# A graph attention layer and an expert mixture on one core: a rearranged prologue and a shorter lead

## The chip, the cores and the metric

The kernel runs on one core of a Trainium2 chip. The core has TensorE (PE, products and transposes, results in the eight banks of PSUM), VectorE (DVE), ScalarE (ACT), GpSimd (POOL) and SyncE (SP, which only issues DMAs here). Each engine works through its own queue in order; semaphores tie the queues together. The metric is the time of one execution in microseconds of the device.

## What is computed

There are 6250 nodes with 256 features, 100000 edges (src, dst) sorted by dst, and eight experts.

```python
q = Xe @ W_dis.T * 0.25                      # Xe = layernorm(x), 16 columns
E = jnp.sum(q[src] * q[dst], axis=-1)
aij, rij = relu(E), relu(-E)
A_sum, R_sum = segment_sum(aij, dst), segment_sum(rij, dst)
XeA_sum = segment_sum(Xe[src] * aij[:, None], dst)
x = x + (XeA_sum + Xe * R_sum[:, None]) / (A_sum + R_sum + 0.01)[:, None]
f = layernorm(x);  w = softmax(f @ Wr + br)
h = relu(bn(f @ W1[e] + b1[e]));  h = relu(bn(h @ W2[e] + b2[e]))
x = x + sum over e of w[:, e] * (h @ Wo[e] + bo[e])
```

## The kernel before

The nodes are 49 blocks of 128 rows. The program has two stages with a barrier between them.

**Prologue** (first `Block`, lines 117 to 631). x is loaded in chunks of eight blocks (`CHUNK`, `load_x`), six full ones and one block. VectorE makes the statistics of a chunk (`statistics`, L464 to L470), ScalarE the root (L337), VectorE the inverse (`inverse`), ScalarE normalises in place (L357). Blocks go on in pairs (`PAIRS`): TensorE transposes a pair (`turn`, L411) into one of two banks, ScalarE copies it out (`turned`, L343), TensorE multiplies by the 16 columns of W_dis (`score`, L422). ScalarE writes q beside the normalised rows and once more for splitting (`scores`, L349, L350), and GpSimd stores rows with q to a table in DRAM, `xn_table` (L309). There are four buffers for x chunks (`xnq`), so a fifth and sixth load wait for the store of the first and second (L236). In the same stage the edges are turned into a list of work: 439 pairs of (tile of 256 edges, block of dst), padded to 440 steps, four steps to a batch, 110 batches, from the highest block down. `npair`, `pref`, the selection (`sels` on VectorE, L394 on TensorE) and the chain L529 to L548 on VectorE make it; it is stored (L263 to L268) and read back. The weights of the experts are kept in two parts, a high one that stays in SBUF (`wh`) and a low one in DRAM (`wl_rows`). Of 24 weights `HW` = 12 are split here: the raw weight lies in `acc`, ScalarE casts it (L367), VectorE subtracts (L555), SyncE stores (L260). At the end VectorE zeroes that part of `acc` (L583) and splits q into three bf16 parts (`split_q`). `many` and `tiles` are a general path for lists of edges that don't fit the plan; it is skipped if the limits by group (`due`, `limit`) hold.

**Main stage** (second `Block`). For a batch k GpSimd issues eight indirect DMAs that fetch 128 rows of `xn_table` each into `rows` (L810, a ring of four batches: batch k waits for the products of batch k - 4). TensorE gets q of the destinations from a one-hot product (`q_of_destinations`, L826), VectorE makes E and its two parts (`weights`, L1119 to L1124), ScalarE scales the rows (`message`, L987), TensorE sums them by a one-hot product (`messages`, L836) and VectorE adds to `acc` (`add`, L1145). The expert part goes in 17 groups of three blocks (the first and last of two) from the highest block down; group by group and expert by expert, one `slot` each, written out by hand as a software pipeline: slot n has layer 1 of expert n, layer 2 of n - 1, layer 3 of n - 2 (L841 to L843, L885 to L887) and, while there are any, batch `LEAD` + n. `LEAD` = 6 batches run before slot 0, and with them the splitting of the other twelve weights (`high_w_`, `low_w_`). So slots 0 to 103 carry a batch and slots 104 to 137 don't. The front of group g (`residual` in four stages, `deviation`, `norm`, two `turn`s and copies `turned`, `logits`, `softmax_1`, `exps`, `softmax_2`, `turn_gates`, `gates`, `split_gates`, `split_x`) runs in the eight slots of the group before, at slots e = 1 to 7 of it; that of group 0 is spread over lead batches 3 to 5. `biases` follow at e = 1 of the group itself.

## Time and profile before

| | |
|---|---|
| median of 3 executions | 1494.38 us (1493.23 to 1494.99) |
| profiled execution | 1493.84 us, its span 1492.2 us |
| PE busy | 1385.4 us, 93% of the span |
| DVE, ACT, POOL busy | 1170.8, 1087.7, 878.0 us |
| mean granted clock of PE | 0.954 of full speed |
| indirect DMAs | 880, 0.946 us median each |
| moved by DMA | 308.34 MB, 207 GB/s |

The span runs from the first to the last instruction of the profiled execution; the time contains a little more. A timeline row gives start, time taken, engine, line of the kernel, operation, tiles and count; what stands in brackets is the idle time of the engine before it and what ended it. A row with a count merges instructions that follow one another. Times in rows of products include a part in which the next has already begun. A granted clock of 1.00 stands for 2.4 GHz, 0.50 for 1.2 GHz.

### The profile page before, as it was taken

The numbers are of one execution on the slowest core, as the hardware profiler recorded it, in microseconds if no ns is written. First come the engines' busy times: TensorE is split into PE (matmuls) and PEld (weight loads), VectorE is DVE, ScalarE is ACT, GpSimd is POOL, SyncE is SP. The second block draws the span as 40 slices with busy tenths as digits, with TensorE's granted clock in tenths as the row PEclk, the third lists the DMA queues.
The fourth block names the chain that finished last, engine by engine and source line by source line (L and its number), as shares of the span: only waits on it lengthen the run. The fifth ranks groups of instructions, "written<-read, shape, count | busy, mean of one in ns | idle before, by whom it ended". The sixth has DMA issues, their size and how long they took to land.

```text
span 1492.2 us, 29495 instructions
## 1 busy us (share of the span) xinstructions
PE 1385.4 (93%) x8986; PEld 1303.2 (87%) x8986; DVE 1170.8 (78%) x3200; ACT 1087.7 (73%) x2221; POOL 878.0 (59%) x917
## 2 busy tenths in 40 slices
PE   4843679999999999999999999999999999999998
PEld 4842468899999999999999999999999999999997
DVE  6552777788888888898888898888888898766664
ACT  5622467777777877787777877887777878777776
POOL 1007777777777777777777777777777774000000
PEclk9656689999999999999999999999999999999999
DMA  7645786777677677677767777777677775444444
GB/s 238 206 152 171 221 250 213 239 216 226 209 220 241 209 243 232 216 235 220 223 211 229 226 220 234 226 223 234 215 219 221 233 225 178 123 150 125 132 133 132
DMA packets 172850, 308.34 MB, mean 207 GB/s; under 512 B 40890, under 2 KB 73462, under 8 KB 172694
## 3 DMA queue, kind: packets, MB, share of 16 engines
q1 hardware_dynamic: 128774, 176.99, 36.8%
q0 software_dynamic: 43920, 129.43, 29.0%
q8 instruction: 78, 1.28, 0.3%
q14 instruction: 78, 0.64, 0.1%
HBM read 285.68 MB, written 20.64 MB: 205 GB/s over the span
## 4 chain that ended last, share of the span: by engine, by line
PE 80%; DVE 4%; issue 3%; POOL 3%; ACT 2%; DMA 1%; DVEq 0%; ACTq 0%; POOLq 0%
PE bank L836 23%; PE bank L841 11%; PE bank L842 11%; PE bank L843 11%; PE bank L885 6%; PE bank L886 6%; PE bank L887 6%; POOL rows L810 3%; PE bank L826 1%; PE bank L905 1%; PE bank L898 1%; ACT h_f L1004 1%; DVE acc L1145 1%; DMA rows<-xn_table,step 1%; DVE xg L1182 0%
## 5 line engine op out<-in xcount | busy, mean ns | idle before, releaser
L810 POOL DMA_INDIRECT rows<-xn_table,step x880 | 868.2, 987 | 268.3 <-issue 259.4
L1004 ACT ACTIVATE h_f<-bank,bn_c,bn_s 128x384 f32<-128x384 f32 (+1 forms) x544 | 355.9, 654 | 193.2 <-PE bank L843 191.0
L987 ACT ACTIVATE rows<-rows 128x256 f32<-128x256 f32 x880 | 377.2, 497 | 95.1 <-DVE rows L1124 93.9
L836 PE MATMUL bank<-rows,hot 128*128 128x258 f32 x1760 | 436.5, 393 | 9.6 <-issue 9.5
L836 PEld LDWEIGHTS bank<-rows,hot 128*128 128x128 f32 x1760 | 340.0, 196 | 53.0 <-issue 11.3
L885 PE MATMUL bank<-wh,h_hi 128*128 128x256 f32 x784 | 244.8, 312 | 3.5 <-issue 3.5
L1227 DVE TENSOR_TENSOR h_lo<-h_f,h_hi 128x384 fp32r<-128x384 f32 (+1 forms) x272 | 145.2, 543 | 124.7 <-ACT h_hi L1019 122.8
L886 PE MATMUL bank<-wh,h_lo 128*128 128x256 f32 x784 | 220.2, 281 | 0.0
L887 PE MATMUL bank<-wl,h_hi 128*128 128x256 f32 x784 | 219.0, 279 | 0.0
L1145 DVE TENSOR_TENSOR acc<-acc,bank 128x258 f32 x440 | 183.2, 416 | 7.5 <-PE bank L836 6.2
L1130 DVE TENSOR_TENSOR hot<-iota,step 128x256 f32<-128x256 f32 x440 | 184.0, 419 | 0.0
L1222 DVE TENSOR_TENSOR h_lo<-h_f,h_hi 128x384 fp32r<-128x384 f32 (+1 forms) x272 | 142.0, 542 | 52.0 <-ACT h_hi L1013 39.6
L841 PE MATMUL bank<-h_hi,wh 128*128 128x384 f32 (+1 forms) x544 | 181.4, 333 | 1.5 <-ACT h_f L1004 1.2
L841 PE MATMUL bank<-xh,wh 128*128 128x384 f32 (+1 forms) x544 | 180.4, 332 | 0.0
L842 PE MATMUL bank<-xl,wh 128*128 128x384 f32 (+1 forms) x544 | 179.9, 331 | 0.0
L843 PE MATMUL bank<-h_hi,wl 128*128 128x384 f32 (+1 forms) x544 | 179.8, 331 | 0.0
L842 PE MATMUL bank<-h_lo,wh 128*128 128x384 f32 (+1 forms) x544 | 179.6, 330 | 0.0
L843 PE MATMUL bank<-xh,wl 128*128 128x384 f32 (+1 forms) x544 | 179.6, 330 | 0.0
L1244 DVE SCALAR_TENSOR_TENSOR acc<-bank,gate,acc 128x256 f32<-128x256 f32 x392 | 165.6, 477 | 17.6 <-PE bank L887 16.0
L885 PEld LDWEIGHTS bank<-wh,h_hi 128*128 128x128 f32 x784 | 147.7, 188 | 8.6 <-issue 6.0
L1019 ACT CAST h_hi<-h_f 128x384 fp32r<-128x384 f32 (+1 forms) x272 | 136.0, 500 | 25.1 <-ACT h_f L1004 2.2
L1013 ACT CAST h_hi<-h_f 128x384 fp32r<-128x384 f32 (+1 forms) x272 | 135.9, 500 | 24.9 <-ACT h_f L1004 1.5
(174 smaller groups left out, 1892.8 us busy)
## 6 DMA issues: line engine op xcount, KB each, us to landing
wl<-wl_rows SPq DMA_DIRECT2D x408, 256.0 KB, 3.9
hot_t<-dst_rows SPq DMA_DIRECT2D x110, 256.0 KB
rows<-xn_table,step POOLq DMA_INDIRECT x880
xn_table<-xnq POOLq DMA_DIRECT2D x6, 1088.0 KB, 5.9
xnq<-in_x SPq DMA_DIRECT2D x6, 1024.0 KB, 7.4
xt_f<-xn_table SPq DMA_DIRECT2D x15, 384.0 KB
xg<-in_x SPq DMA_DIRECT2D x15, 384.0 KB
out<-acc SPq DMA_DIRECT2D x15, 384.0 KB
```

What stands on the lines that cost most here:

```text
L810: pool.indirect_dma_start(out=rows[:, r, s, :], out_offset=None, in_=table_ap, in_offset=bass.IndirectOffsetOnAxis(ap=step[:, r, s:s + 1], ...
L836: mm = M(prod[s % 2][:, 0:MW], hot[:, s, h, :], rows[:, k % RING, s * H + h, 0:MW], start=(h == 0), stop=(h == H - 1))
L841: M(out_, a, hi, start=first, stop=False)
L842: M(out_, a, lo, start=False, stop=False)
L843: return M(out_, b, hi, start=False, stop=last)
L885: M(to(j), hi, wh[:, 2 * NE + e, rhs], start=(k == 0 and j % 2 == 0), stop=False, skip_group_check=True)
L886: M(to(j), lo, wh[:, 2 * NE + e, rhs], start=False, stop=False, skip_group_check=True)
L887: mm = M(to(j), hi, wl[:, 2, e % 2, rhs], start=False, stop=(k == KC - 1), skip_group_check=True)
L987: A(rows[:, r, s, 0:D], rows[:, r, s, 0:D], ACT.Copy, scale=rows[:, r, s, D:D + 1]).then_inc(msg_ready, 1)
L1004: A(h_f[:, m, 0:T], zed[m][:, 0:T], ACT.Relu, bias=bn_c[:, layer, 2 * e + m:2 * e + m + 1], scale=bn_s[:, layer, 2 * e + m:2 * e + m + 1]) ...
L1130: V.tensor_tensor(hot[:, s], iota[:].unsqueeze(1).broadcast_to([P, H, P]), step_dst[:, k % RING, SUB + s * H:SUB + (s + 1) * H].unsqueeze( ...
L1145: V.tensor_tensor(a, a, prod[s % 2][:, 0:MW], ALU.add).then_inc(added, 1)
```

## The change

In the prologue:
- x has a place for every block: four chunks in `rows`, which now belongs to both stages, the rest in the last part of `acc` (`x_end`). No load of x waits. The last chunks are 4, 4 and 1 blocks.
- The load of x comes first on SyncE, the edges after the parameters. The shifted edges `src_r` and `dst_r` are made by GpSimd instead of VectorE.
- TensorE issues eight products of ones at the start, and two products of 512 columns ahead of each pair's turn from pair 1 on, except for pairs 15 to 18, with which the four parts of the selection go now.
- ScalarE stores the table chunks instead of GpSimd and writes q once. GpSimd splits 15 weights instead of ScalarE and VectorE splitting 12; the low part is written over the raw weight in `acc` and stored from there.
- VectorE's order: statistics and inverse of chunks 0 and 1 ahead of the edges, the rest spread between; q is split in two parts, the zeroing of `acc` is shared by ScalarE and VectorE after the stores.
- GpSimd gathers batch 0 before the barrier.

In the main stage `LEAD` is 3, nine weights are split there, three per lead batch, and the front of each group is moved about two slots later. Group 0's front stands behind the third batch in one piece.

The diff, cut to its core ("..." marks what is left out):

```diff
-    LEAD = 6
-    LC = 8
-    CHUNK = [LC] * (NB // LC) + [NB % LC]
+    LEAD = 3
+
+    LC, XB = 8, 4
+    CHUNK = [LC] * (NB // LC - 1) + [LC // 2, LC // 2, 1]
...
-        return LEAD - 2 if g == 0 else LEAD + NE * (g - 1) + 2
+        return LEAD if g == 0 else LEAD + NE * (g - 1) + 4
...
+        rows = sb(top, "rows", [P, RING, SUB, ROW], F32)
...
+        def gather_batch(pool, k):
+            r = k % RING
+            pool.wait_ge(step_in[r], 16 * (k // RING + 1))
+            for s in range(SUB):
+                pool.indirect_dma_start(out=rows[:, r, s, :], out_offset=None, in_=table_ap,
+                                        in_offset=bass.IndirectOffsetOnAxis(ap=step[:, r, s:s + 1], axis=0)).then_inc(gathered[r], 16)
...
             def chunk_of(c):
-                return xnq_t[:] if CHUNK[c] == 1 else xnq[:, c % XB]
+                return rows[:, c] if c < XB else x_end[:, FIRST[c] - XB * LC:FIRST[c] - XB * LC + CHUNK[c]]
...
+                load_x(0)
+                sp.dma_start(wd_in[:], w_dis).then_inc(wd_here, 16)
...
+                for c in range(1, CH):
+                    load_x(c)
...
+                store_low(0, HW // 3 * 2)
                 sp.wait_ge(evac, 1)
...
+                store_low(HW // 3 * 2, HW)
...
+                pool.wait_ge(edges_in, 96)
+                nc.gpsimd.tensor_scalar(src_r[:], src_i[:], -float(MID), None, ALU.add).then_inc(edges_f, 1)
+                nc.gpsimd.tensor_scalar(dst_r[:], dst_i[:], -float(MID), None, ALU.add).then_inc(edges_f, 1)
+
+                for u in range(HW):
+                    w = wh[:, u % 3 * NE + u // 3, :]
+                    pool.wait_ge(raw_in_a[u], 16)
+                    nc.gpsimd.tensor_copy(w, raw_a[u]).then_inc(high_a, 1)
+                    pool.wait_ge(high_a, u + 1)
+                    nc.gpsimd.tensor_tensor(raw_a[u].bitcast(F32R), raw_a[u], w.bitcast(F32), ALU.subtract).then_inc(low_a, 1)
...
                 tiles(pool, body)
 
+
+                pool.wait_ge(q_split, 1)
+                gather_batch(pool, 0)
...
-                    if i == 4:
+                    if i == 4 and c < XB:
                         deviations(c + 1)
+                    if i == 6 and c == XB:
+                        for n in range(XB + 1, CH):
+                            deviations(n)
+                        act.wait_ge(bn_var, 1)
+                        A(bn_d[:], bn_v[:], ACT.Sqrt).then_inc(bn_sd, 1)
+                    if scored is not None:
+                        store_table(scored)
+                        scored = None
+                    if i == 2 and c >= 1:
+                        scores(c - 1)
+                        scored = c - 1
                     if u >= 1:
...
+                for n in range(8):
+                    nc.tensor.matmul(bank[3][:], ones[:], ones[:, 0:1].broadcast_to([P, 512]), start=True, stop=True)
...
+                    if WARM <= u and not SEL <= u < SEL + TC:
+
+                        for _ in range(2):
+                            nc.tensor.matmul(bank[5 + u % 2][:], src_r[:, 0, 0:P], src_r[:, 0:2, :].rearrange("p c e -> p (c e)"), start=True, stop=True)
...
+                    if SEL <= u < SEL + TC:
+                        selection(u - SEL)
...
+                statistics(0)
+                inverse(0)
+                dve.wait_ge(wd_turned, 1)
...
+                for c in range(0, TC, 2):
+                    dve.wait_ge(rowt_done, c + 2)
+                    V.tensor_copy(rows_sb[:, c:c + 2, :], bank[c // 2][:].rearrange("p (c e) -> p c e", e=TE)).then_inc(rowt_copied, 1)
+                dve.wait_ge(q_copied, CH)
+                split_q(slice(XB * LC, NB), x_end[:, :, D:ROW], 2)
+
+                dve.wait_ge(low_out_a, 16 * HW)
+                V.memset(acc[:, ZERO_AT:X_AT], 0.0)
+                for c in range(XB, CH):
+                    dve.wait_ge(table_out[c], 16)
+                link(V.memset(acc[:, X_AT:], 0.0))
...
                 for k in range(LEAD):
-                    messages(k, 0)
-                    messages(k, 1)
-                    q_of_destinations(k + 2)
-                    messages(k, 2)
-                    messages(k, 3)
-                    if k == LEAD - 2:
+                    for s in range(SB):
+                        messages(k, s)
+                    if k == LEAD - 1:
                         turn(0, 0)
                         turn(0, 1)
-                    if k == LEAD - 1:
                         logits(0)
-                        turn_gates(0)
+                    q_of_destinations(k + 2)
...
-                    if g is not None and e == 5:
-                        turn(g, 1)
-                    if slot < NE * NG and e == 1:
+                    if g is not None and e == 6:
+                        turn(g, 0)
+                    if g is not None and e == 7:
+                        logits(g)
+                    if slot < NE * NG and e == 2:
                         biases(slot // NE, 0)
                     if k is None and two:
...
-                    if g is not None and e == 4:
-                        turn(g, 0)
-                    if g is not None and e == 5:
-                        logits(g)
-                    if g is not None and e == 7:
-                        turn_gates(g)
-                    if slot < NE * NG and e == 1 and SIZE[slot // NE] > 2:
+                    if g is not None and e == 6:
+                        turn(g, 1)
+                    if slot < NE * NG and e == 0:
+                        turn_gates(slot // NE)
+                    if slot < NE * NG and e == 2 and SIZE[slot // NE] > 2:
                         biases(slot // NE, 1)
                     if three_:
                         layer_3(*three_, 1)
...
-                        for u in range(k * PER + s, min((k + 1) * PER, NW), 4):
-                            low_w_(u)
-                    if k == LEAD - 3:
+                        for n, u in enumerate(PART[k]):
+                            if n * SB // len(PART[k]) == s:
+                                low_w_(u)
+                    one_hot_t(k + 2)
+                    if k == LEAD - 1:
                         for stage in range(4):
                             residual(0, stage)
-                    if k == LEAD - 2:
                         norm(0)
-                    if k == LEAD - 1:
-                        split_x(0)
-                        softmax_1(0)
-                        softmax_2(0)
-                        split_gates(0)
+                    weights(k + 1)
+                split_x(0)
+                softmax_1(0)
...
+                    if slot < NE * NG and e == 0:
+                        softmax_2(slot // NE)
+                    if slot < NE * NG and e == 1:
                         split_gates(slot // NE)
-                    if slot < NE * NG and e == 1:
+                    if slot < NE * NG and e == 2:
                         biased(slot // NE, 0)
                     if g is not None:
-                        if e == 2:
+                        if e == 4:
                             residual(g, 1)
-                        if e == 3:
+                        if e == 5:
                             residual(g, 3)
-                        if e == 4:
-                            norm(g)
-                        if e == 6:
-                            softmax_1(g)
                         if e == 7:
-                            softmax_2(g)
                             split_x(g)
                     if two:
                         low_2(*two, 0)
@@ -1324,12 +1351,16 @@
                         one_hot(k + 1, 2)
                         add(k, 3, block_at)
                         one_hot(k + 1, 3)
-                    if slot < NE * NG and e == 1 and SIZE[slot // NE] > 2:
+                    if slot < NE * NG and e == 2 and SIZE[slot // NE] > 2:
                         biased(slot // NE, 1)
-                    if g is not None and e == 1:
+                    if g is not None and e == 3:
                         residual(g, 0)
-                    if g is not None and e == 2:
+                    if g is not None and e == 4:
                         residual(g, 2)
+                    if g is not None and e == 5:
+                        norm(g)
+                    if g is not None and e == 7:
+                        softmax_1(g)
```

## Rows read from the trace of the kernel before

**Rows 1.** GpSimd's timeline: start us, us taken, engine, line, operation, tiles, count, [idle before, releaser]
```profile
115.19 1.18 POOL L810 DMA_INDIRECT rows<-xn_table,step  x1 [0.46 <-issue]
...
125.86 0.95 POOL L810 DMA_INDIRECT rows<-xn_table,step  x1 [0.30 <-issue]
...
1250.22 0.95 POOL L810 DMA_INDIRECT rows<-xn_table,step  x1 [0.30 <-issue]
```

**Rows 2.** VectorE's timeline where it takes up the rows of batch 109
```profile
1260.29 0.55 DVE L1119 TENSOR_TENSOR qq<-bank,rows 128x384 f32<-128x384 f32 x1
```

**Rows 3.** busy us by stretch: length, PE, PEld, DVE, ACT, POOL, clock, DMA share, GB/s
```profile
500.00:1250.00 750.00, 749.76 (x4968) 709.47 (x4967) 650.41 (x1765) 594.43 (x1215) 573.18 (x581) 1.00 0.72 226
1280.00:1485.00 205.00, 201.68 (x1393) 195.82 (x1392) 131.68 (x328) 151.94 (x280) 0.00 (x0) 1.00 0.47 139
```

**Rows 4.** TensorE's timeline, the logits products of slots 29, 101, 109 and 117
```profile
506.09 1.49 PE L905 MATMUL bank<-wr_sb,xt_f 128*128 128x8 f32 x12
...
1256.41 1.48 PE L905 MATMUL bank<-wr_sb,xt_f 128*128 128x8 f32 x12
...
1317.81 1.40 PE L905 MATMUL bank<-wr_sb,xt_f 128*128 128x8 f32 x12
...
1372.86 1.40 PE L905 MATMUL bank<-wr_sb,xt_f 128*128 128x8 f32 x12
```

**Rows 5.** timelines of VectorE and GpSimd at the end of the prologue
```profile
97.21 5.18 DVE L583 MEMSET acc<- 128x6144 f32 x1 [1.35 <-ACT dst_i L350]
...
109.75 0.44 DVE L566 CAST q_parts<-dst_i 128x272 bf16<-128x272 f32 x1
...
114.42 0.31 POOL L804 MEMSET xg<- 128x256 f32 x1 [14.95 <-POOLq L117]
```

**Rows 6.** TensorE's timeline in the prologue
```profile
37.15 0.94 PE L394 MATMUL bank<-sels,src_r 128*128 128x440 f32 x2
...
50.05 1.06 PE L411 MATMUL bank<-ident,xnq 128*128 128x128 f32 x4
50.91 1.73 PE L422 MATMUL bank<-wd_t,xt 128*128 128x16 f32 x8
52.48 1.09 PE L411 MATMUL bank<-ident,xnq 128*128 128x128 f32 x4
```

**Rows 7.** timelines of SyncE and VectorE around loads of x
```profile
10.35 0.42 SPq L241 DMA_DIRECT2D xnq<-in_x  x1
...
54.62 0.38 SPq L241 DMA_DIRECT2D xnq<-in_x  x1
...
60.94 2.71 DVE L464 BATCH_NORM_STATS2 stats<-xnq 128x6 f32<-128x256 f32 x8 [6.13 <-DMA xnq<-in_x]
...
64.36 0.17 DVE L470 TENSOR_SCALAR var<-mv 128x8 f32<-128x8 f32 x1
```

**Rows 8.** TensorE alone by stretch: from:to, length, busy (count), granted clock, DMA share, GB/s
```profile
38.80:45.50 6.70, 6.08 (x51) 1.00 0.04 14
45.60:97.00 51.40, 42.77 (x204) 0.50 0.61 208
...
271.70:274.20 2.50, 0.22 (x2) 1.00 0.82 280
274.40:277.60 3.20, 2.87 (x7) 0.50 0.43 125
```

**Rows 9.** VectorE's timeline, first and last of the chain behind the selection
```profile
40.09 0.61 DVE L529 TENSOR_TENSOR below<-iota_s,bank 128x440 f32<-128x440 f32 x1 [4.61 <-PE bank L394]
...
47.44 0.80 DVE L548 TENSOR_SCALAR dclamp<-dclamp,flag 128x440 f32<-128x440 f32 x2
```

**Rows 10.** timelines of ScalarE and VectorE in the prologue
```profile
56.54 1.14 ACT L367 CAST wh<-acc 128x512 fp32r<-128x512 f32 x2
57.58 1.09 ACT L357 ACTIVATE xnq<-xnq,shift,rstd 128x256 f32<-128x256 f32 x2
...
65.13 1.29 DVE L555 TENSOR_TENSOR dst_r<-acc,wh 128x512 fp32r<-128x512 f32 x2
```

More of the change, by code:

```diff
@@ new lines, in _, with parameters, prefixes @@
+                mm.then_inc(wd_turned, 1)
+                def parameters():
+                    pe.wait_ge(par_here, 16 * 10)
+                    for n in range(10):
+                        mm = nc.tensor.transpose(bank[1][:, n * 2 * NE:(n + 1) * 2 * NE], par_in[:, n, :], ident[0:2 * NE, 0:2 * NE])
+                    mm.then_inc(part_done, 1)
+                def prefixes():
+                    pe.wait_ge(n_ready, 1)
+                    nc.tensor.matmul(bank[2][:, 0:TC], tri[:], npair[:], start=True, stop=True)
+                    nc.tensor.matmul(bank[2][:, TC:2 * TC], ones[:], npair[:], start=True, stop=True).then_inc(pref_done, 1)
@@ L522, in _ @@
                                            op0=ALU.is_ge, op1=ALU.mult).then_inc(sel_ready, 1)
-                statistics(2)
-                inverse(2)
+                statistics(4)
+                inverse(4)
+                for c in range(XB + 1, CH):
+                    statistics(c)
+                for c in range(XB + 1, CH):
+                    inverse(c)
                 dve.wait_ge(sel_used, TC)
@@ L777, in _ @@
                     load_step(k + RING)
[L778 removed]
+                    for u in PART[k]:
                         for v in range(KC * u, KC * (u + 1)):
@@ L804, in _ @@
                 nc.gpsimd.memset(xg[:, 1, :], 0.0).then_inc(tail_zero, 1)
[L805 to L807 removed]
+                for k in range(1, NBATCH):
                     after(pool, product, (k - RING + 1) * SB)
[L809 to L811 removed]
+                    gather_batch(pool, k)
             @block.tensor
@@ L1073, in _ @@
                         high_1(*one, 0)
+                    if one:
                         relu(0, *one, 1, mm_1, relu_1)
                         high_1(*one, 1)
+                    if slot < NE * NG and e == 0:
+                        exps(slot // NE)
                     some(0, 2)
-                    if g is not None and e == 5:
-                        turned(g, 1)
+                    if g is not None and e == 6:
+                        turned(g, 0)
                     some(2, 4)
@@ L1082, in _ @@
                         high_2(*two, 0)
-                    if g is not None and e == 3:
+                    if g is not None and e == 5:
                         deviation(g)
@@ L1088, in _ @@
                     some(4, 8)
-                    if g is not None and e == 4:
-                        turned(g, 0)
                     if g is not None and e == 6:
-                        exps(g)
-                    if g is not None and e == 7:
-                        gates(g)
+                        turned(g, 1)
+                    if slot < NE * NG and e == 0:
+                        gates(slot // NE)
             @block.vector
```

276 lines of the change are left out of this document (115 added, 161 removed).

## The prediction

> **What bounds the kernel now.** I read the page first (table above): the span is 1492.2 us, the execution as a whole 1493.84 us (1.6 around it), the median of three runs 1494.38; I add up against 1493.84, and the median lies 0.5 above. Then GpSimd's timeline. The indirect DMAs that fetch message rows follow each other every 1.25 us, eight to a batch, from 115.19 to the last at 1250.22; from batch 1 (125.86) to the end of batch 109 that is 1125.3 us for 109 batches, 10.32 us each, with hardly a pause [rows 1]. VectorE takes up the rows of batch 109 at 1260.29, 9.1 us after they were asked for [rows 2]: TensorE is behind GpSimd by little, so the two nearly tie. From 500 to 1250 TensorE is busy 749.8 of 750 us, and from 1280 to 1485 201.7 of 205 [rows 3]. The logits products mark every eighth slot: slots 29 to 101, which carry a batch, take 750.3/72 = 10.42 us each, slots 109 to 117 without one 55.1/8 = 6.88 [rows 4]. So three stretches add up: a prologue up to the first gather, 110 batches at GpSimd's and TensorE's common pace, and a tail of batch-free slots at TensorE's. In the prologue nothing gathers. The last q comes near 98, VectorE zeroes acc from 97.21 and splits q until 110.2, the barrier lets GpSimd go at 114.42 [rows 5].
>
> **LEAD from 6 to 3.** Batch k is done in slot k - LEAD, so batch 109 moves from slot 103 to 106 and three batch-free slots fewer follow it: 3 x 6.88 = 20.6 us gone from the tail, if gathers remain back to back [rows 1, 4]. Worked from TensorE: three lead batches of 10.32 go, three slots grow by 10.42 - 6.88, in all 20.3; it agrees. What it costs: group 0's chain (residual, deviation, norm, two turns, logits, split) now stands in one piece between batch 2 and slot 0, perhaps 9 us in which TensorE does little (estimate). GpSimd doesn't wait for it, since a gather waits only for the batch four before it, and the eight slots of group 0 have two blocks instead of three, so that TensorE needs about 2/3 of 6.88 plus 3.54 = 8.1 us in them against 10.32 of gathers: 2.2 us are made good per slot, 17 in all. Taken at nothing; if that cover fails, 9 us. The weights per lead batch rise from two to three (two casts and two subtractions of 256 columns each), in gaps of ACT and VectorE: nothing. I counted the steps of the drawn indices: every group's steps end at or before the new limits (the first group at step 10 of 12, the next at 26 of 28), so the general path stays off.
>
> **The front of each group, moved two slots later.** The same instructions in another order; the next slot's gates come after slot 0 of a group instead of before. TensorE has 0.2 us of idle in 750 to lose or gain [rows 3]; each link has half a slot. Taken at nothing, bounds 0 and 16 x 1 us; what lies behind such a wait on TensorE's queue is in a rival below.
>
> **The prologue.** This is where the size is uncertain. A load of x of 1 MB was taken up 6.3 us after its issue (54.62 to 60.94) [rows 7]. Block 0's load goes first now, so its statistics start at about 7 instead of 14.4 and ScalarE starts near 11. x's second load stands behind the same parameter and edge loads as now (issued at 10.35), lands near 16, and its statistics take 3.6 us more (60.94 to 64.53) [rows 7]; ScalarE waits for them inside chunk 0 with the copies for TensorE queued behind, so TensorE stands still for some 2 to 3 us before 20. From there on x is not awaited again: every block has its buffer, and the two stalls on x loads (6.13 at 60.94 and one like it) go.
> TensorE's work per pair of blocks: a turn and a score pass repeat every 2.43 us (50.05 to 52.48), of which the turn 0.86 [rows 6]. The added two products of 512 columns: two of 440 columns took 0.94 with overlap, 0.37 each issued, so 0.43 each and 0.85 a pair. That makes 3.3 us a pair at 1.2 GHz and half at 2.4. From 19.8 on there are: turns 21.5 x 0.86, scores 23.5 x 1.57, added products 18 x 0.85, the selection 20 x 0.37, parameters and prefixes 2.3 (estimate): 18.5 + 36.9 + 15.3 + 7.4 + 2.3 = 80.4, an end at 100.2 when all is at 1.2 GHz. ScalarE needs 1.09 a pair for two normalisations and half as much for the copy [rows 10], VectorE less: TensorE sets this.
> So the granted clock decides. It stood at 2.4 GHz from 38.8 to 45.5, after the selection had run back to back, and at 1.2 from 45.6 to 97 with turns and scores alone, although TensorE was busy 42.8 of those 51.4 us; after 2.5 us with 0.22 of work it was at 1.2 too, from 274.4 to 277.6 [rows 8]. I expect it to fall in the first pauses (before 20), and added products spaced out between turns and scores not to raise it; the selection, 440 columns five at a time, raised it before and I take it that it does so again at its second part (pair 16, near 67.6), and that the added products then hold it. What is left there, 32.6 us, halves to 16.3, with 1.5 of waiting for the last deviations: q done near 85.5.
> The Trainium skill's "TensorE: Matmul & The Clock Gate" (Part 4, PE-mode transpose) says transposes do not count as the engine being busy in the same way; the row from 45.6 to 97 agrees. By it alone the added products would have to hold the clock by themselves, and the sum would rather be the 1466 below.
> Behind that: the last store of the table and its landing, 3 us (estimate), GpSimd's eight gathers of batch 0, 10.4, now ahead of the barrier: 100. VectorE at the same time: its chain from the selection took 8.15 (40.09 to 48.24) [rows 9]; it starts near 75.5; then two splits of q and the biases, 7.8 as from 102.4 to 110.2, row copies 1.3 (estimate), and zeroing of 8546 columns at 5.18/6144 us, 7.2 [rows 5]: 100. The barrier costs 4.2 as now (110.2 to 114.4) and GpSimd's first gather, now batch 1's, comes 0.8 to 1.1 later: 105.5 against 125.86, a gain of 20.4 [rows 1, 5].
> Fifteen weights are split on GpSimd (each a cast and a subtraction of 512 columns), which no row shows. ACT's cast and VectorE's subtraction take 0.57 and 0.64, together 1.21 [rows 10]. I take twice that, 2.4; bounds 1.2 and 4.8. The weights land behind x, near 28 (estimate), so the end is at 64, between 46 and 100. Behind it wait the stores, the zeroing of acc on ACT and VectorE, and GpSimd's own gather. At 2.4 all of it is hidden; at 4.8 the start of batch 1 is near 115. The DMA of step rows waits on SP behind ten of these stores, until 52: hidden by the chain that ends at 84. ACT and VectorE are rid of 12 casts and subtractions (15 us in all), not on the path since TensorE is. TensorE's wait for the shifted edges (GpSimd, near 14.5) before turn 1: inside the first pause.
> "GPSIMD Engine Reference" (section 3.1) of the Trainium skill gives tensor_tensor on this engine 1.96 times VectorE's time; no run here shows it. It would give the weight 2.3 us, and the sum would be the same.
>
> **Sum.** 1493.84 - 20.4 - 20.6 = 1452.8; I say 1453.
>
> **Rivals.**
> (a) The clock never rises in the chunk phase: q done at 100.2, batch 0 gathered by 114.7, barrier, batch 1 at 118.8: gain 7.1, in all 1493.84 - 7.1 - 20.6 = 1466. For it: 51 us at 1.2 GHz in spite of a busy engine, and pauses after which the clock fell. Against it: what the selection did.
> (b) The added products hold 2.4 GHz nearly throughout. TensorE then needs 1.65 a pair and VectorE's order binds: the edges' chain (7), four statistics of 3.6 and the masks (5) stand one behind the other (estimates but for the 3.6), so that the last statistics end near 52, q near 67, VectorE at 84 and batch 1 starts at 88.5: gain 37.4, 1436. Against it: VectorE's own lateness at pairs 2, 6 and 14 makes the very pauses in which the clock falls.
> (c) Splitting on GpSimd takes over: batch 1 starts at 43 + 15p for p us a weight; it decides from p = 4.2, and at 4.8 gives 1462, at 5.5 1473; for it, that no row has this engine on such work.
> (d) Slower: the compressed front makes TensorE wait. In slots 5 to 8 of each group norm, turn, copy, turn, copy, logits, softmax and gates pass between four engines, and behind a turn that waits stand the third layer and the next messages, which TensorE now does without a pause. 16 groups times w: from w = 41/16 = 2.6 us all is lost, at 3.2 the time is 1504. Against it: each link falls at least half a slot, 5 us, after what it needs.
> (e) No change: the prologue ends as late as now plus 20 us, the tail's gain eaten: 1493. It would take a first gather of batch 1 at 146.
>
> **How the numbers follow.** Forecast 0.40 (1446 to 1460 by itself), (a) 0.27, (b) 0.20, (c) 0.05, (d) 0.05, (e) 0.03. The range takes in (a) and the nearer half of (b): 1432 to 1471. A measurement of this kernel can tell about 0.2% from no change. Faster 0.93, within 0.2% 0.02 (part of (e)), slower 0.05.
>
> **What would show it.** Gathers of batch 1 starting at 105 with 1.25 us between gathers as before; batch 109 in slot 106; slots at 10.4 and 6.9. Clock 0.5 from about 20 to 67, then 1.0 until the q products end. If the clock is 1.0 from 20 on, (b); if 0.5 throughout, (a). If ACT's zeroing waits for low parts, (c). If TensorE shows idle at turns or gates in the steady stretch, (d). I am wrong outright if gathers lose their pace, because then the 20.6 goes too.

## The result, and the profile after

The changed kernel takes 1479.77 us (median of 5 runs, 1476.82 to 1484.92) against 1493.40 for the kernel before (5 runs, 1493.23 to 1494.99). The ratio is 0.9909, 95% interval 0.9886 to 0.9932: faster by 0.9%. The forecast was 1453, with 1432 to 1471 as its range: the sign was right, the size was not, and the time lies above the range. The profiled execution took 1481.92 us, its span 1479.9, so 29.1 us more than the sum of 1452.8.

GpSimd's timeline shows the gather of batch 0, then the first of batch 1 behind the barrier, and the last of batch 109 (columns as in [rows 1]):

```profile
96.86 1.17 POOL L127 DMA_INDIRECT rows<-xn_table,step  x1 [34.85 <-DMA step<-step_rows]
...
105.84 0.95 POOL L127 DMA_INDIRECT rows<-xn_table,step  x1 [0.30 <-issue]
120.77 0.31 POOL L849 MEMSET xg<- 128x256 f32 x1 [13.99 <-POOLq L130]
121.44 1.07 POOL L127 DMA_INDIRECT rows<-xn_table,step  x1 [0.36 <-issue]
...
1250.60 0.94 POOL L127 DMA_INDIRECT rows<-xn_table,step  x1 [0.30 <-issue]
```

VectorE takes up the rows of batch 109 here in VectorE's timeline (compare [rows 2]):

```profile
1266.07 0.55 DVE L1151 TENSOR_TENSOR qq<-bank,rows 128x384 f32<-128x384 f32 x1
```

TensorE's timeline has the logits products here. They now stand at e = 7 of a group and not at e = 5, so these rows are slots 31, 103, 111 and 119, where [rows 4] has 29, 101, 109 and 117; the distances, 72 slots with a batch and 8 without, are the same:

```profile
490.61 1.40 PE L946 MATMUL bank<-wr_sb,xt_f 128*128 128x8 f32 x12
...
1246.31 1.40 PE L946 MATMUL bank<-wr_sb,xt_f 128*128 128x8 f32 x12
...
1313.91 1.40 PE L946 MATMUL bank<-wr_sb,xt_f 128*128 128x8 f32 x12
...
1369.59 1.40 PE L946 MATMUL bank<-wr_sb,xt_f 128*128 128x8 f32 x12
```

With [rows 1, 2] beside them the 29.1 us split by subtraction. Prologue: batch 1 starts at 121.44 and not at 105.5, 15.9. Batches 1 to 109: 1251.54 - 121.44 = 1130.1 against 1125.3, 4.8. VectorE's lag behind the last gather: 14.5 against 9.1, 5.4. From there to the end: 213.8 against 231.9 - 20.6 = 211.3, 2.5. Around the span: 0.4. A slot with a batch takes 755.7/72 = 10.50 us (before 10.42), and one without 55.7/8 = 6.96 (6.88). The windows of TensorE alone say the same (length, busy, granted clock, DMA share, GB/s): it was busy 749.76 of 750 in [rows 3] and is no longer, and its clock in the prologue stood at 1.2 GHz from about 17 until near 71.

```profile
60.00:70.00 10.00, 10.00 (x44) 0.50 0.34 114
70.00:80.00 10.00, 10.00 (x69) 0.93 0.32 111
80.00:90.00 10.00, 9.42 (x73) 1.00 0.69 248
...
500.00:1250.00 750.00, 745.58 (x4930) 1.00 0.72 225
```

So there are two places to explain: what starts batch 1, and what costs 0.6 us in each group of eight slots.

**Where the prologue ends.** Four timelines belong together here. GpSimd's, with the last low part:

```profile
60.74 1.27 POOL L323 TENSOR_TENSOR acc<-acc,wh 128x512 fp32r<-128x512 f32 x1
```

SyncE's, with its DMA issues:

```profile
86.18 0.32 SPq L275 DMA_DIRECT2D step_rows<-step_all  x1
92.82 0.37 SPq L279 DMA_DIRECT2D dst_rows<-rows_sb  x1
...
94.24 1.78 SPq L283 DMA_DIRECT2D step<-step_rows  x4
96.07 3.91 SPq L253 DMA_DIRECT2D wl_rows<-acc  x5
```

ScalarE's, where it zeroes its share of acc:

```profile
107.33 3.62 ACT L402 ACTIVATE acc<-ones 128x4096 f32<-128x4096 f32 x1 [17.21 <-DMA wl_rows<-acc]
```

VectorE's, from the last split of q to the end of its zeroing:

```profile
94.46 0.44 DVE L615 CAST q_parts<-dst_i 128x272 bf16<-128x272 f32 x1
108.18 3.04 DVE L640 MEMSET acc<- 128x3584 f32 x1 [13.28 <-DMA wl_rows<-acc]
112.21 4.19 DVE L643 MEMSET acc<- 128x4962 f32 x1 [0.98 <-issue]
```

The last low part was ready on GpSimd at 62.0. Its store was the last of five issued from 96 to 100, because SP has ten stores of low parts in front of its wait for the evaluated steps (86.18) and the other five behind its wait for the turned rows (92.82). acc shares its memory with these low parts, so ScalarE stood 17.2 us and VectorE 13.3 us before they could zero it; the barrier followed at 116.4, and batch 1 at 121.44. In the same queue the reload of the step rows, for which GpSimd's first gather waits, stands behind the stores of the turned rows.

**What costs 0.6 us a group.** VectorE's timeline in slot 6 of a group, around 478:

```profile
477.81 1.06 DVE L1214 TENSOR_SCALAR xg<-acc,mv,rs 128x256 f32<-128x256 f32 x3
478.78 1.26 DVE L1276 SCALAR_TENSOR_TENSOR acc<-bank,gate,acc 128x256 f32<-128x256 f32 x3
```

TensorE's timeline behind it:

```profile
480.14 0.36 PE L926 MATMUL bank<-wh,h_hi 128*128 128x256 f32 x1 [0.28 <-issue]
```

The moved norm of the next group (L1214) now stands in front of finish (L1276), which frees the bank that TensorE's third layer (L926) writes. In the table of TensorE's waits from 280 to 1250 (in total, times, longest) it is the one entry, with twelve waits; the kernel before has no entry there:

```profile
PE bank L926 <- issue: 5.8, 12, 0.7
```

### The profile page after: what moved, and what is told of

It is laid out like the page before. It is cut to its first block, busy times and chain, and to the rows that moved or that the text cites. A ratio compares the mean times of both kernels' runs of the same rounds, so it can differ in the third digit from the quotient of the medians.

```text
span 1479.9 us, 29590 instructions
## 1 busy us (share of the span) xinstructions
PE 1393.8 (94%) x9042; PEld 1305.7 (88%) x9042; DVE 1170.3 (79%) x3185; ACT 1075.6 (73%) x2197; POOL 908.0 (61%) x942
## 4 chain that ended last, share of the span: by engine, by line
PE 78%; POOL 6%; issue 3%; DVE 3%; ACT 1%; DMA 1%; DVEq 0%; ACTq 0%; POOLq 0%
PE bank L877 23%; PE bank L882 11%; PE bank L883 11%; PE bank L884 11%; PE bank L926 6%; POOL rows L127 6%; PE bank L927 6%; PE bank L928 6%; PE bank L867 1%; PE bank L946 1%; PE bank L939 1%; ACT h_f L1041 1%; DMA rows<-xn_table,step 1%; PE bank L963 0%; PE bank L953 0%
## 5 line engine op out<-in xcount | busy, mean ns | idle before, releaser
L877 PE MATMUL bank<-rows,hot 128*128 128x258 f32 x1760 | 427.6, 387 | 9.7 <-issue 9.7
L877 PEld LDWEIGHTS bank<-rows,hot 128*128 128x128 f32 x1760 | 335.0, 193 | 50.0 <-issue 11.1
L926 PE MATMUL bank<-wh,h_hi 128*128 128x256 f32 x784 | 244.6, 312 | 10.2 <-issue 10.2
L1276 DVE SCALAR_TENSOR_TENSOR acc<-bank,gate,acc 128x256 f32<-128x256 f32 x392 | 165.6, 477 | 4.6 <-PE bank L928 2.7
L926 PEld LDWEIGHTS bank<-wh,h_hi 128*128 128x128 f32 x784 | 148.1, 189 | 17.2 <-issue 14.9
```

The source lines that it names most:

```text
L877: mm = M(prod[s % 2][:, 0:MW], hot[:, s, h, :], rows[:, k % RING, s * H + h, 0:MW], start=(h == 0), stop=(h == H - 1))
L926: M(to(j), hi, wh[:, 2 * NE + e, rhs], start=(k == 0 and j % 2 == 0), stop=False, skip_group_check=True)
```

## The experiments

The theory: three losses that add, from the queue order on SP, from the products at 1.2 GHz and from the front's order on VectorE, while the shorter lead gives its full 20.6. The rival: one cause, TensorE's clock, sets the prologue, and the shorter lead has given back part of its gain. Medians below are set against 1479.77; ratios are against the kernel before, run on the same chip each time. Its medians beside the experiments were 1494.83 (the first four), 1494.64 (the next four) and 1495.96 (the last three), and 1493.40 beside the changed kernel, so a difference of medians between these sets is uncertain by 1 to 3 us.

**All stores of low parts ahead of the wait.**
```diff
-                store_low(0, HW // 3 * 2)
+                store_low(0, HW)
                 sp.wait_ge(evac, 1)
...
-                store_low(HW // 3 * 2, HW)
```


> The changed kernel with all fifteen low parts stored before SyncE waits for the work list; before, the last five of them are issued at 96 us, behind the work list's stores and reloads, although they were ready at 62. Theory A (SyncE's order): ACT's and VectorE's zeroing waits only for those five stores, so the zeroing ends near 102, and what then holds the barrier is GpSimd's gather of batch 0, whose last is issued at 106; batch 1's first gather comes at 111 instead of 121.4 and the time falls by 10 us, to about 1470. Theory B (the barrier was late for another reason, the gather of batch 0 or the DMA engines): the zeroing ends earlier but the barrier stays at 120, time unchanged.

Measured: 1471.99 us (1470.88 to 1473.99), ratio 0.9850, interval 0.9834 to 0.9867: 7.8 less. GpSimd's timeline:
```profile
97.99 1.17 POOL L127 DMA_INDIRECT rows<-xn_table,step  x1 [36.79 <-DMA step<-step_rows]
...
110.47 0.31 POOL L848 MEMSET xg<- 128x256 f32 x1 [2.56 <-POOLq L130]
111.14 1.07 POOL L127 DMA_INDIRECT rows<-xn_table,step  x1 [0.36 <-issue]
```
Batch 1 comes 10.3 us earlier (121.44 to 111.14); the medians differ by less, since the profiled execution of the changed kernel was 2.2 above its median. The wait for the stores is gone, and what ends last now is batch 0's gather, which starts at 97.99.

**The lead alone, back to six.**
```diff
-    LEAD = 3
+    LEAD = 6
```


> The changed kernel with LEAD = 6 instead of 3; prologue and order of the front as in the change. Theory A (the lead gives what the sum said): batch 109 is in slot 103 again, gathers keep their pace, 20 us more, about 1500; the changed kernel's other edits together are then worth nothing or cost something against the kernel before (1493). Theory B (the lead gave little, the prologue gave what was gained): less than 8 us more.

Measured: 1500.26 us (1498.01 to 1501.96), ratio 1.0038, interval 1.0024 to 1.0053. It is 20.5 more than with a lead of three, where 20.6 had been forecast: this part keeps its full gain, and without it the rest of the change is slower than the kernel before. The rival loses its second half.

**No idle-time products in the pairs.**
```diff
-                    if WARM <= u and not SEL <= u < SEL + TC:
+                    if u >= len(PAIRS):
```


> The changed kernel without the two added products ahead of each pair's turn (the eight products at the start stay). Theory A (they cost at 1.2 GHz and help only behind the selection): a pair takes 2.45 instead of 3.41 us up to pair 14, the selection starts near 55 instead of 68, the clock rises there and falls again a few us later, the last six pairs take 2.4 instead of 1.8 us; q is done near 80 instead of 90, batch 1's first gather near 111, time 1470. Theory B (they hold the clock): q done at 95 or later, time 1485 or more.

Measured: 1472.17 us (1469.91 to 1474.18), ratio 0.9847, interval 0.9831 to 0.9864. The added products cost 7.6 us in place of giving some. The selection starts at 60.28 and not at 68.26 (55 had been expected; TensorE stood 3.40 us before 56.10), the clock rises in it all the same (near 72) and falls again near 79; batch 1 starts at 112.95.

**Norm behind finish, the first turn behind the third layer.**
```diff
                     if g is not None and e == 5:
-                        norm(g)
...
                     if four:
                         finish(*four)
+                    if g is not None and e == 6:
+                        norm(g)
```


> The changed kernel with the norm of a group's front behind finish at slot 6 instead of ahead of it at the end of slot 5, and the first turn behind layer 3's first half on TensorE. Theory A (the short pauses of TensorE once a group, 0.3 to 0.7 us at the first product of layer 3 in slot 6, come from finish standing behind norm on VectorE): these pauses go, a slot with a batch takes 10.42 instead of 10.49 us, time down by 5 to 9 us, about 1472. Theory B (another link): the pauses stay or move to the turn, time within 2 us.

Measured: 1478.58 us (1473.68 to 1479.8), ratio 0.9880, interval 0.9859 to 0.9901: 1.2 less, which is within the spread of the changed kernel's runs. TensorE's waits moved from the third layer to the messages and q of the destinations (12 waits of its weight load at L877, 5.1 us, and 12 at L867, 3.7), and the slot stayed at 10.50. So norm's place in front of finish is not the cause by itself. That these slots hold too much of the front's work for VectorE is the reading that is left, and the front's old slots, below, test it.

**Four products in each pair, up to pair 14.**
```diff
-                        for _ in range(2):
+                        for _ in range(2 if u >= SEL + TC else 4):
```


> The changed kernel with four added products instead of two ahead of each pair's turn up to pair 14. Theory A (the clock falls in the pauses before 20 us and products spaced between turns and scores don't bring it back): 1.2 GHz up to the selection, 0.86 to 0.97 us more per pair, 14 pairs, selection near 81, time 12 us more, 1492. Theory B (two were too few): the clock stands at 2.4 GHz from some pair on, a pair takes 2.2 us, the selection starts before 60 and the time is 1472 or less.

Measured: 1477.61 us (1473.49 to 1481.06), ratio 0.9894, interval 0.9878 to 0.9911. The time hardly moves, but the clock does. TensorE alone by stretch:
```profile
20.00:30.00 10.00, 10.00 (x77) 1.00 1.11 334
40.00:50.00 10.00, 9.07 (x65) 1.00 0.98 346
50.00:60.00 10.00, 7.24 (x31) 0.64 0.48 168
60.00:70.00 10.00, 10.00 (x42) 0.50 0.32 113
```
Its timeline, where it stood in front of the selection:
```profile
52.76 1.89 PE L466 MATMUL bank<-wd_t,xt 128*128 128x16 f32 x8 [3.69 <-ACT xt L359]
```
At 2.4 GHz a pair takes 2.26 us, with four products in it, against 3.41 at 1.2 with two. Then TensorE overtakes VectorE: ScalarE waits for the variances of chunk 4, whose statistics stand behind the four masks, TensorE stands still for 3.69 us, the clock falls, and the selection runs at 1.2 GHz from 56.94 to 71.7. In the profiled execution, the fastest of the four, batch 1 still came 6.6 us earlier (114.80); the late stores held its barrier as in the changed kernel.

**The front of groups 2 and later in its old slots.** Residuals, deviation and norm are issued two slots earlier again, for groups 2 and later (counted from 0), and their turns and logits stay:
```diff
-        return LEAD if g == 0 else LEAD + NE * (g - 1) + 4
+        return LEAD if g == 0 else LEAD + NE * (g - 1) + (4 if g == 1 else 2)
...
-                    if g is not None and e == 5:
-                        deviation(g)
+                    if g is not None and e == (5 if g == 1 else 3):
+                        deviation(g)
```


> The changed kernel with residual, deviation and norm of groups 2 to 16 back at the slots of the kernel before (norm in the middle of slot 4 instead of the end of slot 5); turns, logits and gates stay where the change put them. Theory A (norm at the end of slot 5 delays finish and layer 3 once a group, and a reordering by one place only moved the pause): TensorE's pauses go, 10.42 us a slot as before instead of 10.49, time down by 6 to 9 us, about 1472. Theory B (the pace comes from the turns' and logits' new places on TensorE): the slot stays at 10.49, time within 2 us.

Measured: 1470.47 us (1467.34 to 1476.25), ratio 0.9832, interval 0.9814 to 0.9850: 9.3 less. By the trace it took 1349.6 from batch 1 to the end, where the changed kernel took 1358.5 and the sum had 1345.7; of the 12.7 us missed there (4.8 + 5.4 + 2.5) 8.9 are back, the tail's among them (211.5 from batch 109 at VectorE to the end). The logits products of slots 31 and 103 stand at 492.49 and 1243.30, 10.43 a slot, and TensorE is busy 749.64 of 750. Three things moved together, residuals, deviation and norm; their shares are not separated. Its table of waits over the same stretch shrinks to this:
```profile
PE bank L877 <- issue: 0.4, 1, 0.4
PE bank L926 <- issue: 0.2, 1, 0.2
```

**The step reload ahead of the row stores, with the early stores of low parts.**
```diff
+                sp.wait_ge(step_out, 16)
+                for k in range(RING):
+                    sp.dma_start(step[:, k % RING, :], step_ap[:, k * SW:(k + 1) * SW]).then_inc(step_in[k % RING], 16)
                 sp.wait_ge(rowt_copied, -(-TC // 2))
```


> The changed kernel with all low parts stored early and the step list reloaded before SyncE waits for the rows. Against the version that only stores early (1472, batch 0's gather from 98 to 108, barrier at 110.5). Theory A (the gather of batch 0 waits for the reload, which stands behind the rows, and then holds the barrier): the gather starts near 93.5, when the table's last store has landed, ends at 103.5; the barrier then follows VectorE's zeroing, which ended at 105, so batch 1 starts near 110 and the time is 1470 or 1471, little less. Theory B (the last store of the table sets the gather): it starts at 97 or later, no change.

Measured: 1469.01 us (1466.74 to 1473.11), ratio 0.9838, interval 0.9817 to 0.9859: 3.0 below the early stores alone, though their ranges overlap. The last store of the table and the gather behind it, on ScalarE's and GpSimd's timelines of this run:
```profile
89.43 0.34 ACTq L368 DMA_DIRECT2D xn_table<-acc  x1
...
96.17 1.17 POOL L127 DMA_INDIRECT rows<-xn_table,step  x1 [35.74 <-issue]
```
And the store with the early stores alone, where the gather stood at 97.99:
```profile
91.21 0.34 ACTq L368 DMA_DIRECT2D xn_table<-acc  x1
```
From store to gather it is 6.7 us here and 6.8 there, although the reload was issued at 91.23 here and at 95.30 there. So the earlier reload has no gain that the trace shows: the gather is 1.8 us earlier because the last q was, in a prologue with the same products whose clock rose near 70.5 and not near 75. That is Theory B's mechanism, and the 3.0 us are not shown to be the reload's.

**Both, and products only from pair 19 on.**
```diff
-                    if WARM <= u and not SEL <= u < SEL + TC:
+                    if u >= SEL + TC:
```


> The changed kernel with all low parts stored early, the step list reloaded before the rows' stores are waited for, and the two added products only from pair 19 on (behind the selection). Theory A (three waits add up: products at 1.2 GHz, SyncE's order, reload): selection near 55 to 58, the clock rises there and the late products hold it to the end, q done near 80, gather of batch 0 from 84 to 94, zeroing until 93, batch 1's first gather near 98, 23 us before the changed kernel's 121.4; time 1457. Theory B (VectorE's statistics or the stores by GpSimd's splitting set the end once TensorE is faster): batch 1 no earlier than 106, time 1465 or more.

Measured: 1462.93 us (1461.36 to 1465.96), ratio 0.9795, interval 0.9779 to 0.9812. Batch 0's gather starts at 88.16 and batch 1 at 101.32. Against the kernel of the step above 6.1 us come from leaving out the products ahead of the selection.

**All mendings together** (early stores, early step reload, late products, front in its old slots).

> All three mendings together: the ten low-part stores ahead of the wait for the evaluated steps, the step reload ahead of the row stores, no idle-time products before the selection's last pair (two per pair from there on), and the residuals, deviation and norm of groups 2 and later back in their old slots. Theory (the losses are separate: the prologue's 20 us between batch 1 at 121.4 and 101.3, and 9 us of the batches' stage): batch 1 again at about 101, as with the late products alone, the slot at 10.43, TensorE 749.6 busy of 750, and the time 1462.9 - 9.3 = 1453.6 (1450 to 1457). Rival (once batches 1 to 3 come early, the two gains overlap, because the first groups after the barrier already run with the gathers as their limit): 1459 to 1462.

(The expectation's "ten" is a slip: all fifteen low parts are stored early.)

Measured: 1452.76 us (1451.36 to 1455.01), ratio 0.9711, interval 0.9694 to 0.9727. The losses add, within the uncertainty between the sets: 27.0 us come back together, where the two kernels that make it up had gained 16.8 (to 1462.93) and 9.3. Batch 1 came at 104.88 and not at the 101 expected: the clock rose near 69 in its selection, near 63 in the kernel with late products. Its slot is 749.66/72 = 10.41. TensorE's timeline shows a pause in it, though:
```profile
57.07 1.89 PE L465 MATMUL bank<-wd_t,xt 128*128 128x16 f32 x8 [2.71 <-ACT xt L358]
```

**The same, statistics of chunk 4 between the masks.**
```diff
                                            op0=ALU.is_ge, op1=ALU.mult).then_inc(sel_ready, 1)
-                statistics(4)
-                inverse(4)
+                    if c == 0:
+                        statistics(4)
+                    if c == 1:
+                        inverse(4)
```


> As the kernel of all three mendings (products only from pair 19), with the statistics of chunk 4 between the first mask and the second. It tells how much of the kernel with four products comes from the order on VectorE alone. Theory: at 1.2 GHz a pair takes 3.1 to 3.3 us and never waits for those statistics, so nothing changes: within 2 us of the kernel of all three mendings, 1452 to 1456. Rival (the stand on ScalarE behind the statistics of chunk 4 held up pairs 14 and 15 at 1.2 GHz too): selection 1 to 3 us earlier, and the time as much lower.

Measured: 1449.88 us (1447.89 to 1454.22), ratio 0.9690, interval 0.9674 to 0.9706. The pause of 2.71 us is gone, the selection starts at 57.71 and not at 61.25, and batch 1 at 103.39 and not at 104.88. That is the rival's side, by the trace; by time alone the two intervals overlap.

**The same, with four products up to pair 14.**

> As the kernel of all three mendings, but with four products in each pair up to pair 14 and the statistics of chunk 4 between the first mask and the second, its inverse behind the second. Theory (the clock fell at 52 us in the kernel of four products because TensorE stood 3.69 us behind the statistics of chunk 4; take that stand away and 2.4 GHz holds through the selection): clock 1.00 from about 20 to 60, pairs 15 to 18 with their selection in about 2.6 us each instead of 4.4, selection done at about 62 from 51, q done at 72 to 76, batch 1 at 92 to 96, time 1444 to 1449. Rival A (the clock falls in the selection all the same, or ScalarE and VectorE cannot follow a pair of 2.3 us): q done at 84 as before, batch 1 at 103 to 105, time 1455 to 1459. Rival B (q is earlier, but the first gather waits for the step rows, which come from the selection through VectorE and SP at about 86 to 88): batch 1 at 98 to 100, time 1450 to 1453.

Measured: 1444.71 us (1443.5 to 1446.54), ratio 0.9664, interval 0.9648 to 0.9680: 3.4% faster than the kernel before. TensorE alone by stretch:
```profile
40.00:50.00 10.00, 10.00 (x68) 1.00 1.08 383
50.00:60.00 10.00, 10.00 (x78) 1.00 0.89 306
60.00:70.00 10.00, 10.00 (x76) 1.00 0.61 212
```
GpSimd's timeline, batch 0 and batch 1:
```profile
80.12 1.17 POOL L127 DMA_INDIRECT rows<-xn_table,step  x1 [19.05 <-issue]
...
92.55 0.31 POOL L850 MEMSET xg<- 128x256 f32 x1 [2.50 <-POOLq L130]
93.22 1.07 POOL L127 DMA_INDIRECT rows<-xn_table,step  x1 [0.36 <-issue]
```
2.4 GHz holds from 20 on through the selection (52.59 to 60.87, 2.34 us between its parts where a cold one takes 4.4) to the last score product at 72.8. Batch 1 comes 11.7 us earlier than in the kernel of all mendings. Against the preceding kernel (1449.88), which differs only in the products ahead of the selection, it is 10.2 us in the profiled executions and 5.2 in the medians, and the ranges of the runs are apart: the added products do pay here. The four products had given 2 us in the changed kernel; on the base of all mendings they were not run without the new order on VectorE, so that it takes both is likely from the pause of 3.69 us, but not shown.

## Why the prediction was right and wrong

**The lead: right.** 20.6 forecast, 20.5 measured by putting it back.

**What bounds the kernel: right, and not used to the end.** The forecast said that GpSimd and TensorE nearly tie and that TensorE was busy 749.8 of 750 us [rows 3]. From that it follows that a pause of TensorE there adds to the time nearly in full; the next step took such pauses at nothing.

**"The front of each group ... taken at nothing": the wrong step behind 9 us.** It rested on each link having half a slot. But each link is queued on VectorE beside work that TensorE waits for. TensorE's pauses, up to 0.7 us each, stand behind norm (1.06 us) and finish; with these two exchanged they moved to the messages, and with residuals, deviation and norm put back 9.3 us return in the 15 groups moved, 0.6 each. Rival (d) had pauses of TensorE by the compressed front, through the turns, but was priced only for 2.6 us a group and more, where it would end slower. The bound of 16 x 1 us stood in the text; the value taken was its lower end, and the range took nothing of it.

**The clock: right where it mattered for the forecast, and that was costly.** A fall before 20 (near 17), no rise by two products a pair, and a rise in the selection: all of it so, though pair 16 began at 70.24 and not at 67.6 and the clock rose near 71. The forecast then knew that the added products would lengthen the pairs ahead of the selection without raising the clock, and counted them (15.3 us for 18 pairs at 1.2 GHz), but never set that against leaving them out; this is the 7.6 us of the experiment without them. Rival (b) had 2.4 GHz nearly throughout, by the two products. The last kernel has this clock, by four products and another order on VectorE, and batch 1 at 93.22 where (b) had 88.5; but TensorE is busy 10.00 of 10 us from 40 to 70 in it, so VectorE's order doesn't bind as (b) had it. VectorE's lateness was, as (b)'s counter-argument said, the pause in which the clock fell. The Trainium skill's "TensorE: Matmul & The Clock Gate" (Part 4, PE-mode transpose) says that transposes do not count as the engine being busy in the same way; the kernel without products, at 1.2 GHz until its selection with turns and scores alone (TensorE busy 10.00 of 10 us from 20 to 40), agrees, though no run has turns without scores.

**"The DMA of step rows waits on SP behind ten of these stores ... hidden": the failing step of the prologue, 10 us.** SP's queue was followed up to the ten stores and not past them. Behind the ten stand a wait for the steps, one for the turned rows, two row stores and the reload, and only then the other five stores, for which zeroing waits. The forecast let the zeroing run as soon as VectorE was free and end at 100, as if a store were issued when its data is ready: 62.0 against 96.07. The sign that it named for rival (c), ScalarE's zeroing waiting for low parts, did show (17.21 us), but the splitting was in time; the queue was the cause.

**Smaller terms of the prologue, 5.6 us.** They are read where the stores are mended, with batch 1 at 111.14 against 105.5. Its first gather of batch 0 is 9.5 late (97.99 against 88.5). Of this 5.5 are q's, whose last copy starts at 91.00 and not 85.5: pair 16 began at 69.10 and not at 67.6, since a pair took 3.41 us and not 3.3 (two products of 512 columns take 1.0, not 0.85), and the clock rose near 75 and not with pair 16. The other 4.0 lie between q and the gather, 7.0 and not the 3 estimated: the table's last store needs 6.8 from issue to gather. The trace of the kernel before already had 7.0 us from issue to landing for its last table store of 136 KB (L309). Against it, from the first gather of batch 0 to that of batch 1 it took 13.2 and not 17: 9.5 - 3.8 = 5.7. In the changed kernel itself q was 1.1 earlier (89.94), hidden behind the stores.

**Splitting on GpSimd: right.** 1.9 us a weight, 2.3 for four of them, against 2.4 taken; done at 62.0 against 64. Rival (c) is out.

**Agreement of the last sum.** The kernel of all mendings takes 1452.76, the forecast was 1452.8. That is luck: it is another kernel, with batch 1 at 104.88 where 105.5 was forecast, but by a shorter way to the selection (61.25, no added products) and a longer one from the table's store to the gather. The range failed for another reason: each of the two steps taken at nothing could cost 10 us and more, the front by the text's own bound and the stores by SP's queue, and neither was let into it; its upper end came from the clock's rival (a).

**What stays open.** The time at which the clock rises in the selection differs between profiled executions of kernels with the same products (near 70.5 with the early reload, 71 in the changed kernel, 75 with the early stores, 80 with the front in its old slots, whose batch 1 starts at 125.02), and the changed kernel's runs spread over 8.1 us where those of before spread over 1.8. That the one causes the other is likely and wasn't tested apart; the last kernel, at 2.4 GHz from 20 to 72, spreads over 3.0. From batch 1 to the end the kernels with the front in its old slots take 1348 to 1350 us where the sum had 1345.7; these 3 to 4 us are open. TensorE's longest wait near there, 6.78 us in the changed kernel, is for group 0's norm, whose cost the forecast took at nothing.

## What to carry to other kernels

Follow a moved DMA to the end of its queue: which waits stand in front of it there, and who waits for its landing; a store whose data is ready in the middle of the prologue may leave at its end. Products that are to raise TensorE's clock cost time while they fail (7.6 us here), so weigh them against none, and look for the pause that undoes them: four of them gained 5.2 us once the pause was removed. When an engine has 0.2 us of slack in 750, squeezing an off-path chain into fewer slots on another engine can cost a pause in every round (0.6 us in each of 15 here); cost such a reordering by the work that now queues in front of what the busy engine waits for, not at nothing.

## What the runs showed of the hardware

VectorE and GpSimd slowed each other while GpSimd split weights and VectorE made the masks. A mask's two operations on 440 columns in VectorE's timeline of the kernel before, with GpSimd idle:

```profile
28.02 0.45 DVE L520 TENSOR_SCALAR below<-iota_s,t_en 128x440 f32<-128x440 f32 x1
28.50 0.68 DVE L521 SCALAR_TENSOR_TENSOR sels<-iota_s,t_st,below 128x440 fp32r<-128x440 f32 x1
```

The same two in the changed kernel, with GpSimd splitting:

```profile
50.15 1.34 DVE L572 TENSOR_SCALAR below<-iota_s,t_en 128x440 f32<-128x440 f32 x1
51.53 0.90 DVE L573 SCALAR_TENSOR_TENSOR sels<-iota_s,t_st,below 128x440 fp32r<-128x440 f32 x1
```

GpSimd's timeline there, the first row started just ahead of the first mask (47.71) and the other two during the masks:

```profile
47.65 1.28 POOL L323 TENSOR_TENSOR acc<-acc,wh 128x512 fp32r<-128x512 f32 x1
48.88 0.77 POOL L321 CAST wh<-acc 128x512 fp32r<-128x512 f32 x1
49.73 1.52 POOL L323 TENSOR_TENSOR acc<-acc,wh 128x512 fp32r<-128x512 f32 x1
```

The operation with one tensor took three times as long (0.45 to 1.34), the one with two a third longer, and GpSimd's subtraction went from 1.28 to 1.52 and back to 1.28 behind the masks. In the last kernel one mask's first operation, at 46.71, took 0.44 and its second 1.59, so which of the two is stretched varies. The statistics of x were not slowed (2.70 for eight blocks beside the splitting at 47.93 in the kernel with four products, 2.71 in [rows 7]). Four masks took 9.3 us where 4 x 1.19 = 4.8 had been their time, and they stand on the chain in front of chunk 4's statistics. The Trainium skill's "GPSIMD Engine Reference" (section 8, Key points) says that the engine shares its SBUF interfaces with VectorE, with contention where VectorE runs in a 2-port mode or reads two SBUF inputs; the trace agrees that the two slow each other, but no run shows in which mode VectorE ran. The forecast had not used it. The Trainium skill's "GPSIMD Engine Reference" gives in section 3.1 1.96 times VectorE's time for an operation on two tensors; here it was 1.28 against VectorE's 0.69 for 512 columns, 1.9 times.

In the kernel with four products and the old order on VectorE TensorE's clock came down at a single stand of 3.69 us, and what followed, turns, scores and selection parts without a pause, ran at 1.2 GHz from 52.8 to 72.6 before it rose again.
